# Region fills moved into attention, a router's last work later in the second expert loop, and two matmuls of each attention pair exchanged

## The chip, the cores and the metric

The kernel runs on one core of one Trainium2 chip. A core has TensorE (PE in the profile, its weight loads PEld), VectorE (DVE), ScalarE (ACT), GpSimd (POOL) and SyncE (SP), which here only issues DMAs; sixteen DMA engines move data. The metric is the device time of one execution in microseconds. The kernel before took 949.2 us, the median of three runs that lay between 947.47 and 950.65.

## The reference, cut to what matters

The input is x, 8 sequences of 512 tokens, 128 wide. The block is a feed-forward layer, attention, and the same feed-forward layer again:

```python
x = x + 0.5 * ffn(layernorm(x))
x = x + attn(layernorm(x))
x = x + 0.5 * ffn(layernorm(x))

def attn(x):                       # 16 heads of 8
    q, k, v = x @ W.T + b each
    probs = softmax(q k^T / sqrt(8))
    return (probs v) @ Wo.T + bo

def ffn(x):                        # 8 experts, the best 2 of each token
    scores = x @ Wr + br
    topk_idx = top_k(scores, 2)
    weights = softmax(scores of the two, -inf elsewhere)
    for i in range(8):
        xi = x * indicator[..., i]
        h = relu(xi @ W1[i] + b1[i])           # 128 -> 512
        out += (h @ W2[i] + b2[i]) * weights[..., i]
```

## The kernel before, in words

All work is float32. The kernel has four stages.

The front normalizes the 32 blocks of 128 tokens, scores them against the router and gives every (token, choice) a slot in one of at most NT = 71 tiles of 128 slots, so that a tile has one expert.

The first expert loop goes over the 71 tiles. POOL gathers a tile's tokens by an indirect DMA (L701), PE transposes them (L1092), multiplies them with the expert's W1 in four matmuls (L1101, `up`), and with W2 in four (L1112, `down`); each is float32 and shows as two in the profile, so eight of each. ACT and DVE apply bias and relu between the two, DVE adds the last bias into `ys` (L1579), and SP stores the tile to HBM (L797). The expert's number is loaded into a register of PE and of ACT for each tile (`value_load`). Tiles 4 to 67 are in a loop on the hardware with a body of four tiles, tiles 0 to 3 and 68 to 70 are written out ahead of it and behind it. SP also does here the region fills. `x_slots` is an array in HBM with a region of 4096 rows of 144 floats for each of the 8 experts, into which the second router will send tokens; a row that gets none must hold zeros and a token number beyond all others. After the store of every second tile SP issues one fill (L804): 128 rows in each of the 8 regions, 576 KB, 32 of them, and one of 72 KB behind the regions (L806).

Attention goes over the 8 sequences. PE computes every block of scores twice: `scores` (L1219) with queries on the partitions, from which DVE takes the maximum of each row (L1688), and later `shifted` (L1228), transposed and with the maximum subtracted by two extra rows of `qx`, from which ACT takes the exponential (L947); `values` (L1240) multiplies four such blocks with v. Each of the two kinds has a ring of three PSUM banks. A sequence has 4 groups of heads g, 4 steps c in each and 4 pairs i in each step: `scores` runs two groups ahead of `shifted`, and a pair is one matmul of each. After pair 2 come the four `values` of the step before, after pair 3 a spare task: transposes, projections and the router of other sequences (`SPARE`). SP's queue holds, in order, what PE needs next: `store_qk` and `expand_qk` bring q and k through HBM into `qx` and `kx`, `place_max` (L766) brings the maxima into `qx` for one group. It waits at each for semaphores. POOL routes the sequence that is two behind: `places` computes destinations, and `send` (L640) issues 8 indirect DMAs into `x_slots`. `norm2` (L590 to L601) makes the normalized rows that `send` sends and that PE transposes in `turn_n` (L1151) for the router's matmul `route` (L1157); DVE finds the best two in `top2`, POOL counts in `choose`, PE ranks in `rank_of`.

The second expert loop has the same tiles again, all written out. SP loads a tile from `x_slots` (L781), at most DEEP = 7 ahead, PE does L1121, L1130 and L1143, DVE writes `ys2` (L1602), and POOL scatters it to `y_rows` by an indirect DMA (L725), in tile order. DVE may write a tile's result only when the scatter of the tile seven before has landed. In this loop the router's work for the last two sequences is done, at tile numbers that are written out for each engine: `n` on PE, ACT and DVE, `m` on POOL. Tiles 0 to 40 need only the first six sequences; tile 41 (EARLY_TILES) and later need the lists that `tile_lists(1)` makes on DVE, and every `send`. The end combines two rows per token and stores the output.

Of the kernel before, what the change touches and what calls it, by code (L numbers as in the profile page):

```python
# [29 lines left out]
P = 128  # L30
# [59 lines left out]
def build(nc, x_in, wr_in, br_in, experts, wqkv_in, wo_in, bqk_in, bvo_in, out):  # L90
    with ExitStack() as ctx:
# [35 lines left out]
        ones_e = sb("ones_e", [P, E])  # L127
        lane = sb("lane", [P, P], BF16)
# [17 lines left out]
        with ExitStack() as ffn_only:  # L146
# [40 lines left out]
            unfilled = sb_ffn("unfilled", [P, ROW])  # L187
# [207 lines left out]
        FILLS = TT + 1  # L395
# [71 lines left out]
        def _(pool):  # L467
# [168 lines left out]
            def send(b, pairs=range(TOPK * BT)):  # L636

                for i in pairs:
                    j, t = i // BT, i % BT
                    nc.gpsimd.indirect_dma_start(  # L640
                        x_slots, bass.IndirectOffsetOnAxis(ap=dest[:, j, t:t + 1], axis=0),
                        xr[:, j, t, :], None).then_inc(sent, 16)

            def attention():
# [13 lines left out]
                def run(b, early, after):  # L658
                    if after:
                        add_bo(b + 1)  # L660
                    if early:
                        expand_v(b, G - 1)
                    else:
                        region_consts()
                        pool.wait_ge(filled, 16 * FILLS)
# [45 lines left out]
            for m in range(NT):  # L711
                if m == 2:
                    places(NB - 2)
                if 2 <= m < 6:
                    send(NB - 2, (2 * m - 4, 2 * m - 3))
                if m == 9:
                    norm2(NB - 1)
                if m == 18:
                    choose(NB - 1)
                if m == 21:  # L720
                    places(NB - 1)
                if 22 <= m < 30:
                    send(NB - 1, (m - 22,))
                pool.wait_ge(y_sb, done(NT + m))
                nc.gpsimd.indirect_dma_start(  # L725
                    y_rows, bass.IndirectOffsetOnAxis(ap=row_to[:, m:m + 1], axis=0),
                    ys2[:, m % DEEP, :], None).then_inc(y_out[m % DEEP], 16)

        @block.sync
        def _(sp):  # L730
# [38 lines left out]
            def load_tiles():  # L769

                for n in range(NT):
                    if n == 0:
                        sp.wait_ge(seq_combined, NB)
                    if n in (0, EARLY_TILES):
                        sp.wait_ge(lists, 1 if n == 0 else 2)
                        sp.wait_ge(sent, 16 * TOPK * BT * (EARLY_BATCHES if n == 0 else NB))
                    k = n % DEEP
# [15 lines left out]
            def store_results():  # L793

                for t in range(NT):
                    sp.wait_ge(y_sb, done(t))
                    sp.dma_start(y_slots[t * P:(t + 1) * P], ys[:, t % AHEAD, :]).then_inc(y_stored[t % AHEAD], 16)  # L797
                    if t % 2 == 0:
                        fill(t // 2)

            def fill(m):

                if m < FILLS - 1:
                    sp.dma_start(x_slots_v[:, :, m, :], unfilled[:].unsqueeze(1).to_broadcast([P, E, ROW])).then_inc(filled, 16)  # L804
                elif m == FILLS - 1:
                    sp.dma_start(x_slots[E * REGION:E * REGION + P], unfilled[:]).then_inc(filled, 16)  # L806

            def attention():
# [6 lines left out]
                def run(b, early, after):  # L815
                    expand_qk(b, G - 1)
                    place_max(b, 1)
                    if after:
# [3 lines left out]
                    place_max(b, 2)  # L822
                    if after:
                        expand_qk(b + 1, 1)
                    place_max(b, 3)
                    if after:
                        expand_qk(b + 1, 2)
                        place_max(b + 1, 0)

# [7 lines left out]
            attention()  # L837
            load_tiles()
# [11 lines left out]
        def _(act):  # L850
# [178 lines left out]
            for n in range(NT):  # L1029
# [4 lines left out]
                elif n == 13:  # L1034
                    nT_out(NB - 1)

                elif n == 21:
                    rank_out(NB - 1)
                elif n == 31:
# [8 lines left out]
        def _(pe):  # L1048
# [195 lines left out]
            def attention():  # L1244
# [19 lines left out]
                def run(b, early, after):  # L1264
                    first = early == 0
                    for g in range(G):
                        ahead = not (after == 0 and g >= 2)
                        for c in range(BT):


                            for i in range(BT):
                                if ahead:
                                    scores(b + (g + 2) // G, (g + 2) % G, c, i)
                                shifted(b, g, c, i)
# [99 lines left out]
            for n in range(NT):  # L1374
# [11 lines left out]
                elif n == 12:  # L1386
                    pe.wait_ge(o_sb, NB)
                    turn_n(NB - 1)
                elif n == 13:
                    route(NB - 1)  # L1390
                elif n == 20:
# [9 lines left out]
        def _(dve):  # L1401
# [406 lines left out]
            for n in range(NT):  # L1808
# [8 lines left out]
                elif 14 <= n < 18:  # L1817
                    for m in range(3 * (n - 14), 3 * (n - 14) + 3):
                        top2(NB - 1, m)
                elif n == 23:  # L1820
                    tile_lists(1)
                elif n == 30:
                    dve.wait_ge(chosen_ready, (BT + 1) * NB)
                    nc.vector.tensor_tensor(gap2[:], top[:, 1, :], top[:, 0, :], ALU.subtract).then_inc(gap2_ready, 1)
                elif n == 33:
                    mix2()
# [34 lines left out]
```

## Time and profile before

| | us |
|---|---|
| median of three runs | 949.2 |
| the profiled execution | 949.26 |
| its span, first to last instruction | 947.5 |
| mean granted TensorE clock | 0.923 of full speed |
| PE busy | 792.8 (84%) |
| DVE busy | 641.8 (68%) |
| ACT busy | 536.9 (57%) |
| POOL busy | 465.4 (49%) |

The span is what the rows lie on; the 1.8 us between it and the execution's time lie around them. Over the span in 40 slices of 23.7 us each, PE's busy tenths are 3449989899026899999999999999999996899980: full in attention from slice 14 on, at 8 and 9 in the first expert loop (slices 4 to 10), empty where attention starts, and at 6 and 8 in slices 33 and 34, in the second expert loop. The chain of work that ended last is 73% PE, 10% DVE, 6% POOL and 6% issue. An engine's share is a mean over stages with different limits; the stretches have to be read one by one.

### The profile page before, as it was taken

How to read it: one execution, taken by the hardware profiler on the slowest of the kernel's cores; microseconds unless marked ns; L12 is line 12 of the kernel's file. 1: busy time of each engine (PE TensorE's matmuls, PEld its weight loads, DVE VectorE, ACT ScalarE, POOL GpSimd, SP SyncE). 2: the span in 40 equal slices, each digit the busy share in tenths (PEclk: the TensorE clock that was granted, in tenths of full speed). 3: DMA queues.
4: the chain of work that ended last, by engine and by line, in shares of the span. 5: the costliest groups of instructions: out<-in, count | busy, mean ns of one | idle time of the engine just before them, and what ended most of it. 6: DMA issues, size and time to landing. Idle time of an engine off the chain costs nothing.

```text
span 947.5 us, 20174 instructions
## 1 busy us (share of the span) xinstructions
PE 792.8 (84%) x5040; PEld 544.4 (57%) x5041; DVE 641.8 (68%) x1884; ACT 536.9 (57%) x1158; POOL 465.4 (49%) x631
## 2 busy tenths in 40 slices
PE   3449989899026899999999999999999996899980
PEld 1118888888013455555555555455555386899970
DVE  6774444444018887888989889888888453756647
ACT  2375555555010576766676666766766763567750
POOL 5186656642668215337466474352422437675540
PEclk9759999999557999999999999999999997999995
DMA  9206767674161321424224251331511112232219
GB/s 329 66 7 159 182 178 183 177 182 124 27 179 46 111 71 38 146 48 146 64 81 125 47 163 44 113 86 35 161 31 30 39 44 60 66 87 73 78 55 262
DMA packets 98647, 98.15 MB, mean 104 GB/s; under 512 B 9968, under 2 KB 82928, under 8 KB 96464
## 3 DMA queue, kind: packets, MB, share of 16 engines
q1 hardware_dynamic: 89936, 79.08, 29.7%
q0 software_dynamic: 8640, 18.24, 7.0%
q8 instruction: 31, 0.51, 0.2%
q14 instruction: 40, 0.33, 0.1%
HBM read 42.29 MB, written 53.94 MB: 102 GB/s over the span
## 4 chain that ended last, share of the span: by engine, by line
PE 73%; DVE 10%; POOL 6%; issue 6%; DMA 2%; ACT 2%; SPq 0%; DVEq 0%; POOLq 0%; ACTq 0%
PE psum L1219 14%; PE psum L1240 13%; PE psum L1228 11%; PE psum L1112 8%; PE psum L1101 7%; PE psum L1130 6%; PE psum L1143 6%; DVE neg_max L1688 3%; POOL rows L544 1%; PE psum L1175 1%; ACT tile_row L1005 1%; DMA xn<-y_rows 1%; POOL y_rows L725 1%; DVE x L1611 1%; PE psum L1092 1%
## 5 line engine op out<-in xcount | busy, mean ns | idle before, releaser
L1688 DVE TENSOR_REDUCE neg_max<-psum 128x1 f32<-128x512 f32 x512 | 329.0, 683 | 52.2 <-PE psum L1219 48.8
L947 ACT ACTIVATE xn<-psum 128x512 f32<-128x512 f32 x512 | 277.7, 598 | 137.1 <-PE psum L1228 135.4
L1219 PE MATMUL psum<-kx,qx 128*128 128x512 f32 x512 | 232.0, 461 | 6.7 <-DVE neg_max L1688 5.0
L1228 PE MATMUL psum<-qx,kx 128*128 128x512 f32 x512 | 202.4, 400 | 1.1 <-ACT xn L947 1.1
L1219 PEld LDWEIGHTS psum<-kx,qx 128*128 128x128 f32 x512 | 99.0, 194 | 139.6 <-DVE neg_max L1688 120.6
L1240 PE MATMUL psum<-xn,vx 128*32 128x512 f32 x1024 | 136.4, 605 | 0.7 <-ACT xn L947 0.7
L1228 PEld LDWEIGHTS psum<-qx,kx 128*128 128x128 f32 x512 | 96.8, 190 | 26.5 <-ACT xn L947 15.5
L725 POOL DMA_INDIRECT y_rows<-ys,row_to x71 | 69.3, 976 | 64.6 <-DVE ys L1602 52.9
L701 POOL DMA_INDIRECT xs<-xn_rows,token x71 | 67.6, 952 | 65.8 <-PE psum L1092 57.6
L1112 PE MATMUL psum<-w_all,hT 128*128 x568 | 79.6, 283 | 11.5 <-issue 10.3
L1112 PEld LDWEIGHTS psum<-w_all,hT 128*128 128x128 f32 x568 | 69.1, 192 | 19.5 <-issue 18.8
L1101 PE MATMUL psum<-xsT,w_up 128*128 128x128 f32 x568 | 77.9, 281 | 2.2 <-issue 0.4
L1130 PE MATMUL psum<-xsT,xn 128*128 128x128 f32 x568 | 78.9, 284 | 0.6 <-ACT xn L888 0.6
L897 ACT ACTIVATE hT<-psum,xn 128x128 f32<-128x128 f32 x142 | 44.3, 363 | 57.6 <-PE psum L1130 57.1
L1143 PE MATMUL psum<-w_all,hT 128*128 x568 | 76.8, 279 | 0.0
L640 POOL DMA_INDIRECT x_slots<-xr,dest x64 | 62.5, 976 | 23.7 <-issue 18.2
L1101 PEld LDWEIGHTS psum<-xsT,w_up 128*128 128x128 f32 x568 | 70.6, 196 | 4.7 <-issue 4.7
L1130 PEld LDWEIGHTS psum<-xsT,xn 128*128 128x128 f32 x568 | 72.7, 200 | 1.0 <-DVE xsT L1585 0.8
L544 POOL DMA_INDIRECT rows<-y_slots,slot_now x64 | 61.3, 958 | 23.6 <-issue 17.1
L1143 PEld LDWEIGHTS psum<-w_all,hT 128*128 128x128 f32 x568 | 70.8, 196 | 0.2 <-issue 0.2
L1571 DVE TENSOR_SCALAR hT<-psum,w_up 128x128 f32<-128x128 f32 x142 | 43.3, 346 | 40.3 <-PE psum L1101 40.3
L876 ACT ACTIVATE hT<-psum,w_up 128x128 f32<-128x128 f32 x142 | 44.3, 363 | 43.8 <-PE psum L1101 43.5
(213 smaller groups left out, 976.2 us busy)
## 6 DMA issues: line engine op xcount, KB each, us to landing
x_slots<-unfilled SPq DMA_DIRECT2D x32, 576.0 KB
qk_rows<-q_parts SPq DMA_DIRECT2D x16, 512.0 KB
qk_rows<-k_parts SPq DMA_DIRECT2D x16, 512.0 KB, 3.7
qx<-qk_rows SPq DMA_DIRECT2D x32, 256.0 KB
kx<-qk_rows SPq DMA_DIRECT2D x32, 256.0 KB
rows<-x_slots SPq DMA_DIRECT2D x71, 72.0 KB
w_all<-in_experts SPq DMA_DIRECT2D x8, 578.0 KB, 8.6
y_slots<-ys SPq DMA_DIRECT2D x71, 64.0 KB, 1.5
```

Source lines behind the costliest of these rows:

```text
L544: nc.gpsimd.indirect_dma_start(rows[:, t, j, :], None, y_slots, bass.IndirectOffsetOnAxis(ap=slot_now[:, j, t:t + 1], axis=0)).then_inc(ro ...
L701: nc.gpsimd.indirect_dma_start(xs[:, t % AHEAD, :], None, xn_rows, bass.IndirectOffsetOnAxis(ap=token[:, t:t + 1], axis=0)).then_inc(xs_in ...
L725: nc.gpsimd.indirect_dma_start(y_rows, bass.IndirectOffsetOnAxis(ap=row_to[:, m:m + 1], axis=0), ys2[:, m % DEEP, :], None).then_inc(y_out ...
L947: nc.scalar.activation(probs[:, c % 2, j, :], ps_st[place], ACT.Exp, scale=HD ** -0.5).then_inc(exp_sb, 1)
L1101: mm = nc.tensor.matmul(ps_h[b][c], w_up[:, k % AHEAD, c * P:(c + 1) * P], xsT[:, b, :], start=True, stop=True)
L1112: mm = nc.tensor.matmul(ps_y[b], hT[:, b, c, :], w_all[:, one(e), W2_AT + c * D:W2_AT + (c + 1) * D].rearrange("p e n -> p (e n)"), start= ...
L1130: mm = nc.tensor.matmul(ps_h[b][c], w_up2[:, n % AHEAD, c * P:(c + 1) * P], xsT2[:, b, :], start=True, stop=True)
L1143: mm = nc.tensor.matmul(ps_y2[b], hT2[:, b, c, :], w_all[:, one(e), W2_AT + c * D:W2_AT + (c + 1) * D].rearrange("p e n -> p (e n)"), star ...
L1219: nc.tensor.matmul(bank, qx[:, g, j, c * P:(c + 1) * P], kx[:, g, j, :], start=True, stop=True).then_inc(s_ps, 1)
L1228: nc.tensor.matmul(ps_st[place], kx[:, g, j, c * P:(c + 1) * P], qx[:, g, j, :], start=True, stop=True).then_inc(st_ps, 1)
L1240: mm = nc.tensor.matmul(ps_acc[32 * j:32 * j + 32, :], vx[:, c, J * g + j, :], probs[:, c % 2, j, :], start=(c == 0 and g % SHARE == 0), s ...
L1688: nc.vector.tensor_reduce(neg_max[:, g % 2, j, c:c + 1], bank, AX.X, ALU.max, negate=True).then_inc(s_max, 1)
```

## The change

`unfilled`, the tile of 128 x 144 that a fill copies, now lies in memory that attention does not reuse. `store_results` has no fills. SP issues in each sequence four: sequence b fills rows 512 b to 512 b + 511 of every region, one fill after each of the three `place_max` of the groups 1, 2, 3 and one at the end; the small one follows attention. POOL's one wait for all the fills is gone; `send(b)` waits for the fills up to sequence b, and SP waits for all before the first load of the second expert loop. In the second loop the last sequence's steps move to later tiles: `norm2` from 9 to 10, `turn_n` from 12 to 18, `route` and its copy from 13 to 19, `top2` from 14..17 to 20..23, `choose` from 18 to 24, `rank_of` from 20 to 27, `places` from 21 to 28, its 8 sends from one at each of 22..29 to two at each of 29..32, `tile_lists` from 23 to 30, and the weights' two steps from 30, 31, 33 to 35, 36, 38. In each pair of attention `shifted` is issued before `scores`.

```diff
             def send(b, pairs=range(TOPK * BT)):
 
+                wait_alone(pool, filled, 16 * BT * (b + 1), pool_waited)
                 for i in pairs:
...
                         region_consts()
-                        pool.wait_ge(filled, 16 * FILLS)
...
-                if m == 9:
+                if m == 10:
                     norm2(NB - 1)
-                if m == 18:
+                if m == 24:
                     choose(NB - 1)
-                if m == 21:
+                if m == 28:
                     places(NB - 1)
-                if 22 <= m < 30:
-                    send(NB - 1, (m - 22,))
+                if 29 <= m < 33:
+                    send(NB - 1, (2 * m - 58, 2 * m - 57))
...
                         sp.wait_ge(sent, 16 * TOPK * BT * (EARLY_BATCHES if n == 0 else NB))
+                        sp.wait_ge(filled, 16 * (TT + 1))
...
                     sp.dma_start(y_slots[t * P:(t + 1) * P], ys[:, t % AHEAD, :]).then_inc(y_stored[t % AHEAD], 16)
-                    if t % 2 == 0:
-                        fill(t // 2)
...
+            def fill(b, i):
+
+                sp.dma_start(x_slots_v[:, :, bass.ds(BT * b + i, 1), :].rearrange("p e o d -> p (e o) d"),
+                             unfilled[:].unsqueeze(1).to_broadcast([P, E, ROW])).then_inc(filled, 16)
...
                     place_max(b, 1)
+                    fill(b, 0)
...
                     place_max(b, 2)
+                    fill(b, 1)
...
                     place_max(b, 3)
+                    fill(b, 2)
...
                         place_max(b + 1, 0)
+                    fill(b, 3)
...
             attention()
+            sp.dma_start(x_slots[E * REGION:E * REGION + P], unfilled[:]).then_inc(filled, 16)
             load_tiles()
...
                             for i in range(BT):
+                                shifted(b, g, c, i)
                                 if ahead:
                                     scores(b + (g + 2) // G, (g + 2) % G, c, i)
-                                shifted(b, g, c, i)
...
-                elif n == 12:
+                elif n == 18:
                     pe.wait_ge(o_sb, NB)
                     turn_n(NB - 1)
-                elif n == 13:
+                elif n == 19:
                     route(NB - 1)
```

POOL's queue in the second expert loop, from the scatters of tiles 5 to 8 on (`y_rows` is a scatter, `xr` rows are `norm2`, `before_b` and `chosen` are `choose`), before:

```order
L725 DMA y_rows<-ys,row_to 17408x128 x4
L590 TENSOR_TENSOR rstd<-var_eps,neg_half 128x4
L594 TENSOR_TENSOR xr<-x,meanvar 128x4x128
L598 TENSOR_TENSOR xr<-xr,rstd 128x4x128
L600 TENSOR_TENSOR xr<-xr,rstd 128x4x128
L601 COPY xr<-ids 128x8
L725 DMA y_rows<-ys,row_to 17408x128 x9
L608 COPY before_b<-before_b 128x8
```

and now:

```order
L726 DMA y_rows<-ys,row_to 17408x128 x5
L591 TENSOR_TENSOR rstd<-var_eps,neg_half 128x4
L595 TENSOR_TENSOR xr<-x,meanvar 128x4x128
L599 TENSOR_TENSOR xr<-xr,rstd 128x4x128
L601 TENSOR_TENSOR xr<-xr,rstd 128x4x128
L602 COPY xr<-ids 128x8
L726 DMA y_rows<-ys,row_to 17408x128 x14
L609 COPY before_b<-before_b 128x8
```

`norm2` stands one scatter later, behind tile 9's, while PE's `turn_n` that waits for its rows stands six tiles later.

SP's queue in the first expert loop, at its start, before:

```order
L797 DMA y_slots<-ys 128x128
L804 DMA x_slots<-unfilled 128x8x144
L797 DMA y_slots<-ys 128x128 x2
L804 DMA x_slots<-unfilled 128x8x144
L797 DMA y_slots<-ys 128x128 x2
L804 DMA x_slots<-unfilled 128x8x144
```

and now the place in attention where the first two fills stand (`max_parts` is `place_max`):

```order
L767 DMA qx<-max_parts 2x16x128
L803 DMA x_slots<-unfilled 128x8x144
L751 DMA qk_rows<-q_parts 128x2x512 x2
L751 DMA qk_rows<-k_parts 128x2x512 x2
L760 DMA qx<-qk_rows 32x2048
L760 DMA kx<-qk_rows 32x2048
L761 DMA qx<-qx 2x2048
L767 DMA qx<-max_parts 2x16x128
L803 DMA x_slots<-unfilled 128x8x144
```

Each fill stands behind a `place_max` and ahead of DMAs that wait for q, k or a free part of `qx`.

PE's queue in attention's first steps (L1219 is `scores`, L1228 `shifted`, L1240 `values`), before:

```order
L1219 MATMUL psum<-kx,qx 128x512
L1228 MATMUL psum<-qx,kx 128x512
L1240 MATMUL psum<-xn,vx 32x512 x4
L1219 MATMUL psum<-kx,qx 128x512
L1228 MATMUL psum<-qx,kx 128x512
```

and now (L1222 is `scores`, L1231 `shifted`, L1243 `values`):

```order
L1231 MATMUL psum<-qx,kx 128x512
L1222 MATMUL psum<-kx,qx 128x512
L1243 MATMUL psum<-xn,vx 32x512 x4
L1231 MATMUL psum<-qx,kx 128x512
L1222 MATMUL psum<-kx,qx 128x512
```

The two kinds have changed places around the `values` and the spare tasks; each kind's own order is as it was.

## Rows read from the trace of the kernel before

**Rows 1.** Busy time by stretch: start:end, length, busy us of each engine, clock, DMA
```profile
70.00:240.00 170.00, 152.47 (x1207) 141.57 (x1207) 79.67 (x284) 95.20 (x211) 93.52 (x127) 0.98 0.64 166
762.00:800.00 38.00, 29.69 (x243) 29.36 (x242) 17.67 (x77) 18.32 (x42) 23.50 (x30) 0.86 0.20 56
```

**Rows 2.** Timeline, second loop: start, us, engine, line, out<-in, [idle before <-releaser]
```profile
788.59 0.29 DVE L1602 TENSOR_TENSOR ys<-psum,xn 128x128 f32<-128x128 f32 x1 [0.17 <-PE psum L1143]
...
792.04 0.97 POOL L725 DMA_INDIRECT y_rows<-ys,row_to  x1 [0.30 <-issue]
793.03 1.05 POOL L590 TENSOR_TENSOR rstd<-var_eps,neg_half 128x4 f32<-128x4 f32 x1
...
795.67 1.04 POOL L598 TENSOR_TENSOR xr<-xr,rstd 128x512 f32<-128x512 f32 x1 [0.18 <-POOL xr L594]
796.86 1.09 PE L1151 MATMUL psum<-ident,xr 128*128 128x128 f32 x4 [8.31 <-POOL xr L598]
...
798.54 1.07 POOL L725 DMA_INDIRECT y_rows<-ys,row_to  x1 [0.17 <-issue]
...
804.61 0.29 DVE L1602 TENSOR_TENSOR ys<-psum,xn 128x128 f32<-128x128 f32 x1 [0.22 <-PE psum L1143]
```

**Rows 3.** Timeline, the same loop where nothing disturbs it: two results
```profile
880.27 0.29 DVE L1602 TENSOR_TENSOR ys<-psum,xn 128x128 f32<-128x128 f32 x1 [0.22 <-PE psum L1143]
...
882.16 0.29 DVE L1602 TENSOR_TENSOR ys<-psum,xn 128x128 f32<-128x128 f32 x1 [0.22 <-PE psum L1143]
```

**Rows 4.** Chain that ended last, in time: the last scatter, start, us, what
```profile
919.91 2.24 DMA y_rows<-ys,row_to
```

**Rows 5.** Timeline, first expert loop, an ordinary iteration: results and fills
```profile
142.04 0.43 SPq L804 DMA_DIRECT2D x_slots<-unfilled  x1
...
143.16 0.29 DVE L1579 TENSOR_TENSOR ys<-psum,w_up 128x128 f32<-128x128 f32 x1 [0.28 <-PE psum L1112]
...
144.23 0.97 PEld L1112 LDWEIGHTS psum<-w_all,hT 128*128 128x128 f32 x8 [0.30 <-issue]
...
145.43 0.29 DVE L1579 TENSOR_TENSOR ys<-psum,w_up 128x128 f32<-128x128 f32 x1 [0.65 <-PE psum L1112]
...
146.11 0.44 SPq L804 DMA_DIRECT2D x_slots<-unfilled  x1
...
147.55 0.29 DVE L1579 TENSOR_TENSOR ys<-psum,w_up 128x128 f32<-128x128 f32 x1 [0.51 <-PE psum L1112]
```

**Rows 6.** Timeline, the same loop's next iteration: results and fill
```profile
150.82 0.29 DVE L1579 TENSOR_TENSOR ys<-psum,w_up 128x128 f32<-128x128 f32 x1 [1.15 <-PE psum L1112]
...
151.88 0.39 SPq L804 DMA_DIRECT2D x_slots<-unfilled  x1
...
152.62 0.29 DVE L1579 TENSOR_TENSOR ys<-psum,w_up 128x128 f32<-128x128 f32 x1 [0.28 <-PE psum L1112]
...
154.54 0.29 DVE L1579 TENSOR_TENSOR ys<-psum,w_up 128x128 f32<-128x128 f32 x1 [0.31 <-PE psum L1112]
```

**Rows 7.** Timeline, the same loop's last iteration: results and the small fill
```profile
227.03 0.43 SPq L806 DMA_DIRECT2D x_slots<-unfilled  x1
...
228.15 0.29 DVE L1579 TENSOR_TENSOR ys<-psum,w_up 128x128 f32<-128x128 f32 x1 [0.28 <-PE psum L1112]
...
230.06 0.29 DVE L1579 TENSOR_TENSOR ys<-psum,w_up 128x128 f32<-128x128 f32 x1 [0.30 <-PE psum L1112]
...
231.96 0.29 DVE L1579 TENSOR_TENSOR ys<-psum,w_up 128x128 f32<-128x128 f32 x1 [0.28 <-PE psum L1112]
```

**Rows 8.** Timeline, attention: a place_max on SP, group 2's first pair on PE
```profile
445.89 0.63 SPq L766 DMA_DIRECT2D qx<-max_parts  x1
450.91 0.40 PE L1219 MATMUL psum<-kx,qx 128*128 128x512 f32 x1
```

**Rows 9.** Timeline, end of attention: the first seven loads, PE's first transpose
```profile
744.33 7.03 SPq L781 DMA_DIRECT2D rows<-x_slots  x7
...
759.37 0.33 PE L1121 MATMUL psum<-ident,rows 128*128 128x128 f32 x1
```

More of the change, by code:

```diff
@@ L127, in build @@
         ones_e = sb("ones_e", [P, E])
+        unfilled = sb("unfilled", [P, ROW])
         lane = sb("lane", [P, P], BF16)
@@ L186, in build @@
             token = sb_ffn("token", [P, NT], I32)
-            unfilled = sb_ffn("unfilled", [P, ROW])
             w_up = sb_ffn("w_up", [P, AHEAD, W2_AT])
@@ L394, in build @@
         CONSTS = 56
-        FILLS = TT + 1
         x_slots_v = x_slots[0:E * REGION].rearrange("(e r p) d -> p e r d", e=E, p=P)
@@ L797, in store_results @@
                     sp.dma_start(y_slots[t * P:(t + 1) * P], ys[:, t % AHEAD, :]).then_inc(y_stored[t % AHEAD], 16)
-                    if t % 2 == 0:
-                        fill(t // 2)
[L801 to L806, printed above, removed]
+            def fill(b, i):
+                sp.dma_start(x_slots_v[:, :, bass.ds(BT * b + i, 1), :].rearrange("p e o d -> p (e o) d"),
+                             unfilled[:].unsqueeze(1).to_broadcast([P, E, ROW])).then_inc(filled, 16)
             def attention():
@@ L1033, in _ @@
                     turn_attn_out(NB - 1)
-                elif n == 13:
+                elif n == 19:
                     nT_out(NB - 1)
-                elif n == 21:
+                elif n == 28:
                     rank_out(NB - 1)
-                elif n == 31:
+                elif n == 36:
                     act.wait_ge(gap2_ready, 1)
@@ L1385, in _ @@
                     project_out(NB - 1)
-                elif n == 12:
+                elif n == 18:
                     pe.wait_ge(o_sb, NB)
                     turn_n(NB - 1)
-                elif n == 13:
+                elif n == 19:
                     route(NB - 1)
-                elif n == 20:
+                elif n == 27:
                     pe.wait_ge(route_sb, NB)
@@ L1816, in _ @@
                     moments2(NB - 1)
-                elif 14 <= n < 18:
-                    for m in range(3 * (n - 14), 3 * (n - 14) + 3):
+                elif 20 <= n < 24:
+                    for m in range(3 * (n - 20), 3 * (n - 20) + 3):
                         top2(NB - 1, m)
-                elif n == 23:
+                elif n == 30:
                     tile_lists(1)
-                elif n == 30:
+                elif n == 35:
                     dve.wait_ge(chosen_ready, (BT + 1) * NB)
                     nc.vector.tensor_tensor(gap2[:], top[:, 1, :], top[:, 0, :], ALU.subtract).then_inc(gap2_ready, 1)
-                elif n == 33:
+                elif n == 38:
                     mix2()
```

## The prediction, written before the changed kernel ran

> **What bounds the kernel now.** I read the busy time by stretch first, to see where PE, the chain's main engine (73%), is not full. In attention it is full from the first whole sequence on. In the first expert loop it is busy for 152.5 of 170 us, and early in the second loop for 29.7 of 38 us at a clock of 0.86 [rows 1]. Then I read the timelines of these two places.
>
> In the second loop PE stands idle for 8.31 us before L1151, released by POOL's L598 [rows 2]. That is `turn_n` at tile 12, waiting for `norm2`. POOL was not slow, it was late: two sends lie ahead of each of its scatters of tiles 2 to 5, so the scatter of tile 8 starts at 792.04, when PE has already finished tile 11 (its result is written at 788.59). Only then come the power, the subtraction and the product that PE waits for.
>
> In the first loop nothing waits for long, but the results don't come evenly. Where nothing disturbs PE, two results are 1.89 us apart [rows 3]. In an ordinary iteration of the hardware loop, the third and fourth tile take 145.43 - 143.16 = 2.27 and 147.55 - 145.43 = 2.12 us, and the next iteration's first one 150.82 - 147.55 = 3.27 us [rows 5, 6]. The gap lies before a weight load and has "issue" as its reason: PE's sequencer is late, no engine is. One fill is issued 0.7 us after the first result, one 0.7 us after the third. Two irregular iterations say what goes with it. In one the fill comes 1.06 us after the first result instead of 0.68, and the third tile takes 154.54 - 152.62 = 1.92 us [rows 6]. The last iteration has the 72 KB fill instead of the first and none instead of the second, and its third and fourth tile take 1.91 and 1.90 us [rows 7]. So I take the excess of these two tiles to belong to the fills in flight; by which path a fill delays the sequencer, the rows don't say.
>
> **The change part by part. Sum against the profiled execution, 949.3 us (span 947.5 and 1.8 around it), 0.1 above the median of the runs shown.**
>
> *Router work later in the second loop.* From result 11 to result 13 there are 804.61 - 788.59 = 16.0 us [rows 2]. Two undisturbed tiles take 3.8 [rows 3]. `turn_n` shows 1.09 us at the lower clock [rows 2], so about 0.6 at the full one; `route`, eight short matmuls and the wait for the copy between, I estimate at twice that, 1.1. That makes 5.5, so the excess is 10.5 us: 8.3 of waiting and about 2.2 in which PE works at the lower clock after standing idle. Does it come back at tile 18? In the new order PE reaches `turn_n` at 788.6 + 6 x 1.89 = 799.9. POOL does one scatter more ahead of `norm2`, 1.27 us (0.97 and 0.3 between), so L598 ends at 796.7 + 1.3 = 798.0: 1.9 us of cover. What is late next is a result: tile 17's needs the scatter of tile 10, now behind `norm2`, at 798.54 + 1.27 = 799.8; a scatter lands 2.24 us after its issue [rows 4], at 802.1, while the result is due at 788.6 + 6 x 1.89 = 799.9. DVE is 2.2 us late; but PE has `turn_n` and `route` to do then, 1.7 us, and the two of them cover most of it. I estimate 0.3 for the rest. `top2`, `choose`, `rank_of`, `places` and `tile_lists` move by the same 6 or 7 tiles on every engine and cost there what they cost now. The sends go two to a tile, 3 x 1.27 = 3.8 us against 1.89 a tile, so POOL falls behind by 4 x 1.9 = 7.7 us, 4 tiles, and with the landing 5.3 tiles; the limit is 7. So nothing waits; without that margin it would cost up to 2 us. This term: -10.2 us, between -6 (DVE's 2.2 us reach PE, and another 2 with the sends) and -10.5.
>
> *Fills out of the first loop.* 32 big fills and a small one leave. 15 of the 16 iterations show the excess of (2.27 - 1.91) + (2.12 - 1.90) = 0.58 us [rows 5 to 7]: 8.7 us. The iteration's first tile (3.27) has 1.38 above 1.89, and here no row without fills tells how much is the loop's own branch; the last iteration can't, since its first tile still follows a fill of the one before. I leave it at 0 in the sum. If the fills had the same part in it as in the third tile, 16 x 0.36 = 5.8 us more would go. The lower bound is 0: the gaps might be the loop's own. This term: -8.7 us, between 0 and -14.5.
>
> The Trainium skill (Runtime: NRT & Kernel Launch, section Instruction fetch mechanics) says that the sequencer fetches instructions through a DMA queue of its own, one 16 KiB block ahead, and that a taken branch costs a fetch when its target lies outside the two-page window. By that rule a gap would stand behind the branch, at the first tile, and not at the third and fourth. The trace agrees for the 3.27 and not for the other two. By the rule alone this term would be 0, and it is the second case below.
>
> *Fills in attention.* 32 fills come into a stretch in which PE is full, four in each sequence. SP issues each behind a `place_max` and then waits several microseconds anyway. Nothing on SP is late by the issue itself (0.43 us [rows 5]). What could be late is data. The tightest place is group 2: its `place_max` starts at 445.89, and PE's first pair of the group at 450.91, 5.0 us later [rows 8]. In the queue the fill is behind it. I take 0. If a fill held up PE's sequencer here as it does in the first loop, 32 x 0.29 = 9.3 us would come back. POOL's wait in `send` is for fills two sequences old: nothing is queued that isn't already landed.
>
> *The wait before the first load.* The loads start at 744.33 and take 7.0 us; PE's first transpose of the loop is at 759.37 [rows 9], 15 us later. Two big fills and a small one now lie just ahead. Even if the first load moved by 5 us, it would be hidden: 0, and up to +1.
>
> *`shifted` first.* Each kind keeps its own order and its own distance of one pair and, around `values` or a spare task, the same work between two of its kind. A ring's wait is between two matmuls of the same kind, so it stays. `shifted` comes one matmul, 0.40 us as shown [rows 8] and less from issue to issue, earlier against `values` and the spare task, and `scores` later. The first use of a group's maxima moves up too, to the place of L1219 at 450.91, which is 5.0 us behind its `place_max` [rows 8]. I take 0. Bounds: 0.40 us once in each sequence, at the one wait that the exchange can lengthen or shorten, is 8 x 0.40 = 3 us on either side.
>
> Sum: 949.3 - 10.2 - 8.7 = 930.4 us.
>
> **The rivals.**
>
> 1. *Loop gaps stay* (or come back in attention with the fills). For it: the gaps found are inside the hardware loop, where registers and a branch are in play. Against it: the last iteration, the same code, has none at its third and fourth tile [rows 7]. 949.3 - 10.2 = 939.1 us.
> 2. *The first tile of each iteration gains too.* For it: the second fill is still under way when it starts. Against it: a branch is taken there. 930.4 - 5.8 = 924.6 us.
> 3. *The stall moves instead of going.* POOL's backlog makes DVE late at tile 17 and in the sends, and PE idles and falls to the lower clock again: the 2.2 us of DVE, 2 of the sends and 2.2 of clock come back, 930.4 + 6.1 = 936.5 us. Against it: `turn_n` and `route` stand just there.
> 4. *Slower.* The fill's price on PE's sequencer follows it into attention and is higher there, since PE there has no slack. 18.9 us have been gained, so it decides at 18.9 / 32 = 0.59 us a fill, twice what it costs in the first loop. At the largest gap that an iteration shows (1.38 us, at its first tile) for each second fill, and 0.36 for each other, it is 16 x 1.74 = 27.8, and 958.2 us. Against it: attention has large transfers of q and k in its queue now, 512 KB each, and PE is full beside them.
>
> **How the numbers follow.** Forecast 0.50, rival 1 0.24, rival 2 0.12, rival 3 0.10, rival 4 0.04. The time is the forecast's, 930.4; its own range is 927 to 935 by the bounds of attention and of tile 17. The range of 8 in 10 takes in rivals 1 and 3 and most of 2: 923 to 941. A difference within 0.3% (2.8 us) can't be told from none here. Faster needs under 946.4: all cases but the fourth, less a little for what I have not seen, 0.94; same 0.03; slower 0.03.
>
> **What would show it.** Step by step in the profile of the changed kernel: PE's idle time before L1154 (`turn_n`) under 1 us, and a clock near 1.00 from 770 to 800 us; the third and fourth result of an iteration in the first loop 1.9 us apart, and the loop's 170 us down to about 161; the first tile's interval at 3.3 (forecast) or 2.9 (rival 2); a sequence of attention as long as now. The forecast is wrong if the intervals of the first loop stay at 2.27 and 2.12, if DVE's L1605 waits for the landing of scatters at tile 17 and PE idles behind it, or if a sequence takes longer than now, with PE waiting for `place_max` or for issue.

## The result and the profile after

The changed kernel takes 921.7 us, the median of four runs from 920.17 to 924.56, beside 949.6 us for the kernel before (947.47 to 950.65). The ratio is 0.972, with a 95% interval of 0.970 to 0.975. The forecast was 930.4 us: the sign is right, the gain is 9 us larger than forecast, and the time lies 1.3 us under the low end of the range.

The profiled executions differ by 949.26 - 920.17 = 29.1 us, and so do the spans (947.5 and 918.4). From the timelines I took five points of each kernel: the first and the 71st result of the first expert loop, attention's last `values`, and the first and last result of the second loop.

| stretch, us | before | after | difference |
|---|---|---|---|
| start to first result of the first loop | 76.0 | 75.6 | -0.3 |
| first expert loop, first to last result | 160.8 | 141.0 | -19.8 |
| last result to attention's last `values` | 521.6 | 524.3 | +2.7 |
| to the first result of the second loop | 7.5 | 6.0 | -1.5 |
| second loop, first to last result | 153.4 | 143.8 | -9.6 |
| to the end | 28.3 | 27.6 | -0.6 |

The forecast had 8.7 for the first loop and 10.2 for the second, and 0 for attention. The page of the kernel after has the first loop's second product without PE idle time, and little is left before its weight loads:

```profile
PE 783.9 (85%) x5040; PEld 541.7 (59%) x5041; DVE 640.9 (70%) x1884; ACT 537.5 (59%) x1158; POOL 466.6 (51%) x631
...
L1115 PE MATMUL psum<-w_all,hT 128*128 x568 | 76.8, 278 | 0.0
...
L1115 PEld LDWEIGHTS psum<-w_all,hT 128*128 128x128 f32 x568 | 68.9, 192 | 2.4 <-issue 0.6
```

The last number of a row is the idle time before the group. The page before has this for the same two groups, 11.5 and 19.5 us of it, nearly all "issue":

```profile
L1112 PE MATMUL psum<-w_all,hT 128*128 x568 | 79.6, 283 | 11.5 <-issue 10.3
...
L1112 PEld LDWEIGHTS psum<-w_all,hT 128*128 128x128 f32 x568 | 69.1, 192 | 19.5 <-issue 18.8
```

The busy times by stretch of the kernel after answer to [rows 1], each moved with its place:

```profile
70.00:231.00 161.00, 144.02 (x1207) 138.65 (x1206) 79.67 (x284) 95.56 (x211) 101.28 (x134) 0.96 0.21 61
...
759.00:797.00 38.00, 37.69 (x338) 37.50 (x337) 25.49 (x118) 26.41 (x58) 29.46 (x32) 1.00 0.28 85
```

DMA in the first loop fell from 0.64 to 0.21. In the second loop PE is busy for 37.7 of 38 us at a clock of 1.00, where it was 29.7 at 0.86. The first loop's results in the timeline after, one iteration and its neighbours (tiles 28 to 32), answer to [rows 5, 6]:

```profile
132.45 0.29 DVE L1582 TENSOR_TENSOR ys<-psum,w_up 128x128 f32<-128x128 f32 x1 [0.51 <-PE psum L1115]
134.25 0.29 DVE L1582 TENSOR_TENSOR ys<-psum,w_up 128x128 f32<-128x128 f32 x1 [0.28 <-PE psum L1115]
136.16 0.29 DVE L1582 TENSOR_TENSOR ys<-psum,w_up 128x128 f32<-128x128 f32 x1 [0.29 <-PE psum L1115]
138.06 0.29 DVE L1582 TENSOR_TENSOR ys<-psum,w_up 128x128 f32<-128x128 f32 x1 [0.28 <-PE psum L1115]
140.65 0.29 DVE L1582 TENSOR_TENSOR ys<-psum,w_up 128x128 f32<-128x128 f32 x1 [0.51 <-PE psum L1115]
```

The intervals are 1.80, 1.91, 1.90 and 2.59 us, where they were 1.80, 2.27, 2.12 and 3.27. Third and fourth tile give 0.58 an iteration, as forecast. The first tile gives 0.68 more, over 16 iterations 10.9 us, and that is the term that I left at 0.

In the second loop, PE, which had waited 8.31 us before `turn_n` [rows 2], goes straight on into it. The timeline after, POOL, PE and DVE:

```profile
778.28 1.04 POOL L599 TENSOR_TENSOR xr<-xr,rstd 128x512 f32<-128x512 f32 x1 [0.18 <-POOL xr L595]
...
781.00 0.60 PE L1154 MATMUL psum<-ident,xr 128*128 128x128 f32 x4
...
783.29 0.29 DVE L1605 TENSOR_TENSOR ys<-psum,xn 128x128 f32<-128x128 f32 x1 [2.25 <-DMA y_rows<-ys,row_to]
...
800.45 0.18 PE L1165 MATMUL psum<-before_b,ones_bf 128*128 128x40 bf16 x1 [0.36 <-POOL before_b L614]
...
812.66 0.45 PE L1124 MATMUL psum<-ident,rows 128*128 128x128 f32 x1 [4.13 <-DVE xsT L1588]
```

POOL's product ends at 779.3, 1.7 us ahead of `turn_n` (forecast 1.9). The row of 783.29 is the result of tile 17: DVE does wait there for the landing of tile 10's scatter, 2.25 us (forecast 2.2), and PE does not idle behind it. From the result of tile 16 (779.30) to that of tile 19 (786.85) there are 7.55 us, three tiles of 1.89 and 1.9 more, of which `turn_n` and `route` are 1.7. At `rank_of` POOL's backlog does reach PE, for 0.36 us. The 4.13 us in the last row are `tile_lists` on DVE. They stand in the kernel before too (4.13 us, at 828.01).

### The profile page after: what moved, and what is told of

Read it like the earlier page. It is cut to its first block, busy times and chain, and to the rows that moved or that the text cites. A ratio compares the mean times of both kernels' runs of the same rounds, so it can differ in the third digit from the quotient of the medians.

```text
span 918.4 us, 20219 instructions
## 1 busy us (share of the span) xinstructions
PE 783.9 (85%) x5040; PEld 541.7 (59%) x5041; DVE 640.9 (70%) x1884; ACT 537.5 (59%) x1158; POOL 466.6 (51%) x631
## 4 chain that ended last, share of the span: by engine, by line
PE 75%; DVE 12%; POOL 4%; issue 4%; ACT 2%; DMA 2%; DVEq 0%; POOLq 0%; ACTq 0%; SPq 0%
PE psum L1231 14%; PE psum L1243 13%; PE psum L1222 12%; PE psum L1104 7%; PE psum L1115 7%; PE psum L1133 7%; PE psum L1146 6%; DVE neg_max L1691 3%; DVE x L1614 2%; POOL rows L545 1%; PE psum L1178 1%; ACT tile_row L1008 1%; PE psum L1095 1%; PE psum L1124 1%; ACT tile_row L1006 1%
## 5 line engine op out<-in xcount | busy, mean ns | idle before, releaser
L1231 PE MATMUL psum<-qx,kx 128*128 128x512 f32 x512 | 228.9, 452 | 4.0 <-DVE neg_max L1691 3.1
L1222 PE MATMUL psum<-kx,qx 128*128 128x512 f32 x512 | 206.7, 412 | 3.5 <-DVE neg_max L1691 1.9
L1231 PEld LDWEIGHTS psum<-qx,kx 128*128 128x128 f32 x512 | 96.6, 190 | 135.1 <-ACT xn L950 109.3
L1243 PE MATMUL psum<-xn,vx 128*32 128x512 f32 x1024 | 137.2, 608 | 0.7 <-ACT xn L950 0.7
L1222 PEld LDWEIGHTS psum<-kx,qx 128*128 128x128 f32 x512 | 100.2, 196 | 30.9 <-DVE neg_max L1691 15.3
L1133 PE MATMUL psum<-xsT,xn 128*128 128x128 f32 x568 | 77.0, 280 | 0.6 <-ACT xn L891 0.6
L1115 PE MATMUL psum<-w_all,hT 128*128 x568 | 76.8, 278 | 0.0
L1146 PE MATMUL psum<-w_all,hT 128*128 x568 | 76.1, 278 | 0.0
L1133 PEld LDWEIGHTS psum<-xsT,xn 128*128 128x128 f32 x568 | 70.7, 196 | 1.0 <-DVE xsT L1588 0.8
```

The costliest lines, as they stand in the source:

```text
L1115: mm = nc.tensor.matmul(ps_y[b], hT[:, b, c, :], w_all[:, one(e), W2_AT + c * D:W2_AT + (c + 1) * D].rearrange("p e n -> p (e n)"), start= ...
L1133: mm = nc.tensor.matmul(ps_h[b][c], w_up2[:, n % AHEAD, c * P:(c + 1) * P], xsT2[:, b, :], start=True, stop=True)
L1146: mm = nc.tensor.matmul(ps_y2[b], hT2[:, b, c, :], w_all[:, one(e), W2_AT + c * D:W2_AT + (c + 1) * D].rearrange("p e n -> p (e n)"), star ...
L1222: nc.tensor.matmul(bank, qx[:, g, j, c * P:(c + 1) * P], kx[:, g, j, :], start=True, stop=True).then_inc(s_ps, 1)
L1231: nc.tensor.matmul(ps_st[place], kx[:, g, j, c * P:(c + 1) * P], qx[:, g, j, :], start=True, stop=True).then_inc(st_ps, 1)
L1243: mm = nc.tensor.matmul(ps_acc[32 * j:32 * j + 32, :], vx[:, c, J * g + j, :], probs[:, c % 2, j, :], start=(c == 0 and g % SHARE == 0), s ...
```

## The experiments

First one edit at a time, and the changed kernel without the exchange.

**The fills alone** (the changed kernel with the second loop's old tile numbers and `scores` first).

> The kernel before with the moved region fills alone (four transfers of eight tiles' rows a sequence, none in the first expert loop). Theory A (the fills account for everything that the changed kernel gains before attention, 19.8 us in the first expert loop, and for the 2.7 us that its attention stage is longer): 949.6 - 20.1 + 2.7, about 932.3 us, with last-sequence additions of the two streams' part (20.4 us before, 23.4 us in the changed kernel from the last-but-few accumulator copies to the last values product) at 23.4 us. Theory B (the 2.7 us come from shifted standing first in each pair): about 929.6 us and that end part at 20.4 us. Rival (part of the first loop's gain needs the other edits): over 935 us.

929.1 us beside 948.0, ratio 0.980 (0.979 to 0.981): theory B. The first loop is 141.04 us, as in the changed kernel (141.03). So the first loop's gain comes from taking the fills out of it. From the first to the last copy of the accumulator (a measure of attention that the exchange's runs below explain) it takes 418.9 us, as before, so the 2.0 us that the changed kernel has more there aren't the fills'.

**The router work alone.**

```diff
-                if m == 9:
+                if m == 10:
                     norm2(NB - 1)
...
-                elif n == 12:
+                elif n == 18:
                     pe.wait_ge(o_sb, NB)
                     turn_n(NB - 1)
...
```

> The kernel before with the last sequence's router work at the later tiles of the second expert loop alone. If the 11.7 us that the changed kernel gains behind attention are this edit's: 938 us. If my forecast's term stands alone (-10.2 us): 939.4 us. If part of it came from the fills having left x_slots earlier or from POOL being less behind: over 942 us.

939.7 us, ratio 0.992 (0.990 to 0.993). Its span is 10.0 us shorter than before's, and the second loop, first to last result, 143.4 against 153.4 us: the forecast's term of 10.2. By the medians it is 8.3 us; the profiled execution of before is 1.3 us above the median of these runs.

**The exchange alone, and the changed kernel without it.**

```diff
                             for i in range(BT):
+                                shifted(b, g, c, i)
                                 if ahead:
                                     scores(b + (g + 2) // G, (g + 2) % G, c, i)
-                                shifted(b, g, c, i)
```

> The kernel before with shifted ahead of scores in each pair alone. Theory A (the order costs nothing): 949.6 us, steady sequences 57.6 us. Theory B (the order costs the 2.7 us that attention is longer in the changed kernel, at its end): 952.3 us, with the last part of attention 3.0 us longer. Rival (the order gains, and the fills cost more than 2.7 us): under 947 us.

> The changed kernel with scores ahead of shifted again in each pair. Theory A (the order costs nothing, the fills cost attention 2.7 us): 921.7 us. Theory B (the order costs 2.7 us): 919.0 us. Rival (the order is what keeps the steady sequences as short as they are under the fills): over 924 us, with steady sequences above 57.6 us.

The exchange alone: 949.4 us, ratio 1.001 (0.9995 to 1.002), so it can't be told from before. Without the exchange: 919.4 us, ratio 0.970 (0.969 to 0.971), which overlaps with the changed kernel's interval. These times don't decide it. The traces show a difference. ACT copies the accumulator 16 times in attention. From the first copy to the last it takes 420.9 us where `shifted` is first (the exchange alone; the changed kernel) and 418.8 to 419.0 where `scores` is (before; the fills alone; the router alone; the changed kernel without the exchange). The first row is of the changed kernel, the second of the one without the exchange:

```profile
L956 ACT ACTIVATE acc_sb<-psum x16: 597/599/600, 321.2 to 742.1; 128x512 f32<-128x512 f32 x16
```

```profile
L956 ACT ACTIVATE acc_sb<-psum x16: 597/600/600, 322.0 to 740.8; 128x512 f32<-128x512 f32 x16
```

Up to the 15th copy the exchange is 0.9 us faster (717.60 - 321.20 = 396.4 against 719.35 - 322.02 = 397.3; 1.0 us between the exchange alone and before). From the 15th to the last it is 24.5 against 21.5 us. The timeline of the changed kernel shows the place: `turn_n` (L1154) in the last sequence. It writes into the PSUM bank that the spare tasks share, and waits until DVE has read `turn_acc`'s product out of it into `attn`.

```profile
723.38 0.91 DVE L1535 TENSOR_SCALAR first_row<-tile_f 128x41 int32<-128x41 f32 x1
724.21 0.34 DVE L1715 RECIPROCAL recip<-psum 128x32 f32<-128x32 f32 x1
724.59 0.49 DVE L1720 TENSOR_TENSOR attn<-psum,recip 128x128 f32<-128x128 f32 x2
725.13 0.66 PE L1154 MATMUL psum<-ident,xr 128*128 128x128 f32 x4 [1.84 <-DVE attn L1720]
...
726.59 1.94 PE L1243 MATMUL psum<-xn,vx 128*32 128x512 f32 x8
```

and without the exchange:

```profile
725.39 0.66 PE L1154 MATMUL psum<-ident,xr 128*128 128x128 f32 x4 [0.38 <-DVE attn L1720]
...
726.67 1.06 PE L1243 MATMUL psum<-xn,vx 128*32 128x512 f32 x8
```

In both kernels DVE works off the tile lists first (`first_row` is their last step) and comes to `attn` at about the same time, 724.6 and 724.9. With the exchange PE is there earlier, waits 1.84 us instead of 0.38, and then the granted clock falls, by the stretches of the changed kernel:

```profile
722.60:725.00 2.40, 0.68 (x5) 0.19 (x1) 2.26 (x7) 0.94 (x2) 1.61 (x3) 1.00 0.85 251
725.00:726.60 1.60, 1.47 (x9) 0.89 (x9) 0.07 (x1) 0.78 (x2) 0.00 (x0) 0.85 0.00 0
726.60:728.50 1.90, 1.90 (x10) 0.24 (x9) 0.00 (x0) 1.29 (x3) 0.00 (x0) 0.50 0.14 40
```

At 0.50 (1.2 GHz) the eight `values` take 1.94 instead of 1.06 us, and from 728.50 to 730.00 the clock is still 0.65. The 3.0 us lie in this place: from the 15th copy to the `values` behind `route` there are 730.98 - 717.60 = 13.4 us with the exchange and 729.67 - 719.35 = 10.3 without it. Of these 3.1 us the longer wait is 1.5; the rest goes with the lower clock. The kernel with the exchange alone has the same: 1.79 us before its L1151 at 745.37, and 0.50 behind it.

The three edits alone give -18.9, -8.3 and +1.4 us by the medians, -25.8 together. The changed kernel has -27.9 beside the 949.6 us measured with it, and -26.3 beside these runs' 948.0.

**Every fill of attention twice**, the second into an array that nothing reads.

```diff
+                sp.dma_start(spare_slots_v[...], unfilled[...]).then_inc(filled_spare, 16)
```

> The changed kernel with every fill of attention issued a second time, into an array that nothing reads, with a semaphore of its own that is waited for at the very end. Theory A (the fills cost attention nothing, since PE runs it from the sequencer queue without late instructions and DVE, ACT and PE share no bound with the queue): within 0.3% of the changed kernel's 921.7 us, first to last accumulator copy 420.9 us as there. Rival (each fill costs PE's sequencer the 0.29 us of a late instruction, as in the first expert loop): 32 x 0.29, about 9 us longer, 931 us. Second rival (the doubled traffic delays the loads of q and k or the scatters of the last sequence): over 935 us.

923.3 us, ratio 0.974 (0.972 to 0.977; the changed kernel 0.970 to 0.975). From first to last copy 420.9 us, as with one fill each. A second fill costs attention nothing that can be seen, and that the first costs nothing is in the run of the fills alone.

Then the first loop: by what do the fills reach PE's sequencer?

**No load of the expert's number**, fills still in the loop. The second product takes the weights of another expert than it should.

```diff
-                e = pe.value_load(expert[0:1, one(4 * i + k)], min_val=0, max_val=E - 1)
+                e = k
```

> The kernel before, with PE's load of the expert's number into a register for each tile's second product of the first expert loop left out: the product takes the weights of expert 0 to 3 by the tile's place in the iteration, so this part of the computation is another. Theory L (what the fills delay is that load out of SBUF): the iteration falls to that of the changed kernel or below it, 8.2 us or less, first loop 141 us or less, time about 929 us or less, with the fills still there. Theory F (what the fills delay is the fetch of PE's instructions in the hardware loop): intervals stay at 3.27, 1.80, 2.27 and 2.12 us, time 948 us.

919.4 us, ratio 0.970 (0.968 to 0.972). The loop is 131.7 us, shorter by 29.2 than before and by 9.3 than in the changed kernel. Its timeline, SP and DVE, in which the fills go on as before:

```profile
134.79 0.29 DVE L1579 TENSOR_TENSOR ys<-psum,w_up 128x128 f32<-128x128 f32 x1 [0.28 <-PE psum L1112]
136.78 0.29 DVE L1579 TENSOR_TENSOR ys<-psum,w_up 128x128 f32<-128x128 f32 x1 [0.29 <-PE psum L1112]
...
145.05 0.44 SPq L804 DMA_DIRECT2D x_slots<-unfilled  x1
...
148.75 0.43 SPq L804 DMA_DIRECT2D x_slots<-unfilled  x1
```

The first tile's interval is 136.78 - 134.79 = 1.99 us, and the other three 1.80 to 1.90. An iteration is 7.58 us, four times 1.90. So theory F, a fetch of instructions that the fills delay, doesn't hold by itself: without the load, neither the fills nor the jump back cost an iteration anything. The profile's counts of the instruction queues say the same. The first two rows are of the kernel before (the changed kernel and the one with two loads have the same), the other two of the kernel before with the loop written out, which comes below:

```profile
q8 instruction: 31, 0.51, 0.2%
q14 instruction: 40, 0.33, 0.1%
```

```profile
q8 instruction: 42, 0.69, 0.3%
q14 instruction: 47, 0.39, 0.1%
```

The numbers behind the colon are packets and MB, and the rows don't say which engine a queue serves. If each jump back fetched its instructions anew, the hardware loop should have moved about as much as the written-out code or more; it moved less, and the same with larger gaps and with smaller ones. The Trainium skill (Runtime: NRT & Kernel Launch, section Instruction fetch mechanics), which the prediction weighs, names a fetch for a branch whose target lies outside the two-page window. The trace agrees in that these branches, which show no fetch, also cost nothing once the load is gone; the prediction took the rule to hold for this branch without asking where its target lies.

**The load kept, its value not used**, so again with other weights.

```diff
-                                          w_all[:, one(e), W2_AT + c * D:...
+                                          w_all[:, one(k), W2_AT + c * D:...
```

> The kernel before, with PE's load of the expert's number kept where it is, and a product that takes the weights of expert 0 to 3 by the tile's place in the iteration, so this part of the computation is another. Theory L (the load itself is what costs): intervals of the first loop 3.26, 1.80, 2.26 and 2.14 us as before, time 948 us. Rival D (what costs is the products' address worked out from the register): as with the load left out, 7.58 us an iteration, 919 us.

925.4 us, ratio 0.976 (0.974 to 0.978), loop 137.6 us. Both theories miss, D (919) by less than L (948): the load alone costs the first tile 0.4 us (interval 2.39 in the rows below, 1.99 with no load) and the others nothing.

```profile
138.36 0.29 DVE L1579 TENSOR_TENSOR ys<-psum,w_up 128x128 f32<-128x128 f32 x1 [0.28 <-PE psum L1112]
140.75 0.29 DVE L1579 TENSOR_TENSOR ys<-psum,w_up 128x128 f32<-128x128 f32 x1 [0.68 <-PE psum L1112]
```

Of the 1.88 us that an iteration loses beside fills (9.46 - 7.58), 0.40 come with the load (7.98) and 1.48 only where the products take their address from it.

**The load issued twice**, in the changed kernel, no fills in the loop.

```diff
                 e = pe.value_load(expert[0:1, one(4 * i + k)], min_val=0, max_val=E - 1)
+                e = pe.value_load(expert[0:1, one(4 * i + k)], min_val=0, max_val=E - 1)
```

> The changed kernel with PE's load of the expert's number issued twice for each tile of the first expert loop (no fills in that loop). If a load's time is hidden outside the iteration's first tile: only the first tile grows, from 2.58 us by what one load takes. If the sequencer's time adds up: all four tiles grow, above 9 us an iteration against 8.2, time 935 us or more. Rival (loads cost only beside fills): 921.7 us.

968.2 us, ratio 1.021 (1.019 to 1.023). All four tiles grow, the second to fourth to 2.42, 2.61 and 2.52 us and the first to 3.34 (means over the loop). One iteration is 10.89 against 8.20, so another load takes at least 2.69 / 4 = 0.67 us of the sequencer's time, and as "issue" it stands before the weight loads. Its rows by group, from 140 to 200 us, and two results:

```profile
L1116 PEld LDWEIGHTS psum<-w_all,hT 128*128 128x128 f32 x176 | 21.3, 191 | 14.1 <-issue 14.1
```

```profile
142.65 0.29 DVE L1583 TENSOR_TENSOR ys<-psum,w_up 128x128 f32<-128x128 f32 x1 [0.91 <-PE psum L1116]
145.25 0.29 DVE L1583 TENSOR_TENSOR ys<-psum,w_up 128x128 f32<-128x128 f32 x1 [0.99 <-PE psum L1116]
```

The Trainium skill (DMA: Bandwidth & Descriptors, section Latency and other measured facts) gives a `tensor_load` a floor of about 600 ns; the 0.67 us here agree.

**The load ahead of the transposition and the first product.**

```diff
             def step(i, k, more1, more2):
+                e = pe.value_load(expert[0:1, one(4 * i + k)], min_val=0, max_val=E - 1)
                 if more2:
                     turn(i, k + 2)
```

> The kernel before with each tile's load of the expert's number moved ahead of the transposition and the first product that stand before its second product. If the load only costs where the products that need it follow it at once: an iteration below 8.2 us, time 929 us or less. Rival (the load holds PE's sequencer for its whole length wherever it stands, and what the sequencer has issued ahead is too short to cover it): 9.46 us an iteration and 948 us, or longer, since the late instructions then stand ahead of DVE's and ScalarE's work of the next tile too.

945.3 us, ratio 0.997 (0.996 to 0.998), loop 157.7 us, 3.1 less than before. The gaps mostly change their tiles: the means are 1.91, 1.94 and 2.54 us for the second to fourth tile and 2.87 for the first. An iteration has 9.20 us, where the rival said 9.46 and the theory less than 8.2, so the rival is nearly right: the load costs at the new place almost what it cost at the old.

**The first loop written out**, in the kernel before and in the changed one.

```diff
-            with eng.Fori(1, (NT - 2) // 4) as i:
+            for i in range(1, (NT - 2) // 4):
```

> The kernel before with the first expert loop's iterations written out one after the other on all engines: no branch, no loop counter, more instructions. Theory F (the late instructions need the loop's jump back, and the fills lengthen the fetch that follows it): all intervals 1.9 us, first loop 160.8 - 16 x (9.46 - 7.6), about 131 us, time 948.0 - 30, about 918 us. Rival L (the fills delay the register load, jump or no jump): only the first tile's surplus goes, 16 x 0.7, about 937 us. Second rival (straight code needs as many fetches as the loop, delayed by the fills alike): 945 to 950 us or more.

> The changed kernel with the first expert loop's iterations written out one after the other on all engines. If the 2.59 us of each iteration's first tile are the jump back: intervals all 1.9 us, 16 x 0.69, about 11 us off 921.7: 910.7 us. If they are the price of any fetch of new instructions: no gain or a loss, 921 to 926 us, with late instructions at other places of the loop.

Before written out: 925.5 us, ratio 0.976 (0.974 to 0.977), loop 137.5 us. The changed one: 913.3 us, ratio 0.963 (0.962 to 0.965), loop 131.9 us with every interval at 1.90. Theory F's 918 and rival L's 937 us both miss the first, which lies between them. The load is still there in both kernels. My reading is that without loop counters and their register arithmetic the sequencer has room for it, unless fills run beside it. These cost 137.5 - 131.9 = 5.6 us in straight code and 19.8 in the loop. The gain in time is 8.4 and not 11, of which the loop has 9.2; its first result comes 1.3 us later (76.97 against 75.64).

**The best version**: written out, and `shifted` first in all sequences but the last.

```diff
                             for i in range(BT):
-                                shifted(b, g, c, i)
+                                if after:
+                                    shifted(b, g, c, i)
                                 if ahead:
                                     scores(b + (g + 2) // G, (g + 2) % G, c, i)
+                                if not after:
+                                    shifted(b, g, c, i)
```

> The changed kernel with the first expert loop written out (913.3 us so far) and shifted ahead of scores in every sequence but the last. Theory (the exchange shortens the steady sequences by 1.0 us in all, and costs 3.0 us at one place, where PE waits 1.84 us for DVE's attn ahead of turn_attn in the last sequence and then runs 6 us at a granted clock of 0.69 to 0.74): first to last accumulator copy 420.9 - 3.0, about 418 us, time about 910.3 us. Rival (the wait there stands whatever the last sequence's own order, since it is DVE's routing lists that come late against a PE that runs ahead): 420.9 us and 913.3 us.

909.2 us, ratio 0.958 (0.956 to 0.960), 38 us under before. That is 4.1 us under the written-out kernel with the exchange everywhere (0.962 to 0.965), and here the times show the difference too. The accumulator copies:

```profile
L956 ACT ACTIVATE acc_sb<-psum x16: 597/599/600, 313.6 to 731.6; 128x512 f32<-128x512 f32 x16
```

That is 418.0 us, 2.9 less than with the exchange everywhere (forecast 3.0), and the wait before the last sequence's `turn_n` (L1154; the expectation calls it `turn_attn`) is back at 0.35 us. The last sequence's own order decides it.

## Why the prediction was right or wrong

- *Router work later, -10.2.* Right. Alone it takes 10.0 us off the span. The stall went, PE's idle time before L1154 is nil there, and the clock from 759 to 797 us is 1.00. What was named as late next did come, as forecast: DVE's L1605 waits 2.25 us for a scatter at tile 17, and `turn_n` and `route` cover it. The one place where POOL's backlog reaches PE is `rank_of`, 0.36 us, which was not named. Rival 3 didn't happen.
- *Fills out of the loop, third and fourth tile, -8.7.* Right: 1.91 and 1.90 us, 0.58 an iteration.
- *The same, first tile, 0.* This is the step that failed, by size: 10.9 us. I left it at 0 since no row of before had a first tile without fills. Rival 2 had the right tile and half the amount (0.36 an iteration; it was 0.68). What was missing from both was what the gaps need: the register load and the address taken from it (an iteration has 9.46 us with both, 7.98 with the load alone, 7.58 with neither). That the sequencer has the least lead behind the jump, so that the delay shows most at the first tile, is my reading of it and not shown.
- *The rule on branches.* The prediction let it make the fills' term 0, by taking a fetch at each jump back for granted. The term was -19.8, and the instruction queues of the hardware loop moved less than those of the written-out code.
- *Fills in attention, 0.* Right: with the fills alone it has 418.9 us from first to last copy, as before, and doubling them changes nothing.
- *The wait before the first load, 0 to +1.* Right, no wait came: the second loop starts 6.0 us behind the last `values`, before 7.5. The 1.5 us are TensorE's clock. From 760 to 766 us the granted clock before is 0.67 and then 0.76, and at this place it is 1.00 in the changed kernel. The router work alone has the lower clock and 7.4 us too; the fills alone, the exchange alone and the kernel before without the load have 5.9, so it belongs to no one edit. Why the clock falls in some of the kernels stays open.
- *`shifted` first, 0 ± 3.* The size is inside the bounds, +2.0 us, but by luck: it is a gain of 1.0 and a loss of 3.0 at one place, where PE waits for DVE and the clock falls, and that was not seen. The other 0.7 us of the table's +2.7 lie ahead of the first copy, in a part that goes from 103.7 to 105.3 us over all the kernels, whatever their fills and their order.
- *Rival 1 and rival 4* had the fills' price as the loop's own, or as following them into attention. Neither holds.

The forecast said 18.9, the span gave 29.1. The first tile's 10.9, 1.5 at the second loop's start and the smaller gains around make it more, attention's 2.7 less.

What stays open: whether a fill lengthens the load itself or the work on the address that follows it, and by which path. That the sequencer's work per tile adds up until it passes 1.9 us is the reading that fits all six kernels with a changed first loop, but its parts were not measured alone, beside the 0.67 us of one more load. No run has the written-out loop beside fills and without the load, so the 5.6 us that fills cost there could be the load's or a later fetch of instructions. Why the steady sequences gain 1.0 us with `shifted` first stays open too.

## What to carry to other kernels

Where a hardware loop shows "issue" as the reason of gaps, count what the sequencer does for each tile beside the products (register loads, addresses worked out from them, the counter), since here bulk transfers cost time only where a register load and its use stood beside them; take the load out once to see what it is worth, and write the loop out if it must stay. Move bulk transfers to a stage whose sequencer has no loads, and see whether doubling them changes anything. When an edit lets an engine run ahead, look at the one place where another engine is late anyway: a wait of 1.84 us cost about its own length again in clock here.

## What the runs showed of the hardware that I had not expected

- One more register load for each tile takes at least 0.67 us of PE's sequencer. Left out of the first loop, with fills running and the addresses fixed, the load that was there gives back 29.2 us for 64 tiles.
- Transfers of 576 KB that have nothing to do with PE's data cost it 19.8 us in a loop with loads, 5.6 in straight code with loads, and nothing that shows in a loop without loads.
- DVE waited 2.25 us for a scatter to land, and PE lost nothing by it, as 1.7 us of other matmuls stood there.
- PE stood 1.84 us, and its granted clock was then 0.85, 0.50 and 0.65 in the stretches up to 730 us; after 0.38 us at the same place it stayed at 1.00.
